# Two-layer 3x3 convolution with group norm: one pool of 25 row slots, layer 1 run from the last row to the first, 9 rows kept in HBM between the layers

## The chip, the cores and the metric

One core of one Trainium2 chip. The metric is the time of one execution on the device in microseconds; the kernel before takes 2763.25 us (median of 3 runs, 2760.35 to 2763.83). Everything is fp32.

## What is computed

The input is 8 images of 8 channels, 1024 x 1024. Two layers follow one another; each adds to its input a 3x3 convolution (8 to 8 channels, padding 1) of the group-normalised input:

```python
def _gn(v, G=4, eps=1e-5):          # moments over 2 channels x 1024 x 1024 of one image
    ...
    return ((g - m) / jnp.sqrt(s + eps)).reshape(v.shape)

x = x + _L0_conv_ref(_gn(x), L0_conv_weight, L0_conv_bias)
x = x + _L1_conv_ref(_gn(x), L1_conv_weight, L1_conv_bias)
```

So a layer can't begin on an image before the moments of its whole input are known: those of x for layer 0, those of y (the output of layer 0) for layer 1. An image is 32 MB, more than the core's on-chip memory.

## The kernel before, in words

**Rows.** The host lays an image out as 34 rows of 128 partitions x 2048 values (1 MB); rows 0 and 33 are the halo. One step convolves two neighbouring rows into one: step l of layer 0 (l = 0 to 32) takes x rows l and l+1 and gives y row l, in the slot of x row l; step k of layer 1 (k = 0 to 31) takes y rows k and k+1 and gives output row k. The moments' scale is folded into the weights `w_conv`, the mean into `out_bias` (group norm is never applied to the data). `convolve` gives a step to TensorE, into one of two PSUM tensors `acc0` and `acc1` by turns; ScalarE evicts it (`evict`, L448); `free(t)` makes TensorE wait for the eviction of the step two before.

**One image** is: a small strip step (`convolve_strip`, L802, the columns at the seams between blocks), 33 steps of layer 0, the moments of y, 32 steps of layer 1. VectorE takes the statistics (BN_STATS, four instructions a row): `count_y` of each y row in layer 0, and `count_x` (L534) of each x row of the *next* image, some in layer 0 and some in layer 1. `x_weights` and `y_weights` turn them into weights, with two small averages over the partitions on TensorE (`pilot_x`, `sum_x`, `pilot_y`, `sum_y`, L721), a root on ScalarE (L430), and `bias_x` / `bias_y` (L741) on TensorE.

**Storage.** 18 rows of an image (`CACHED`: three of every four, up to row 23) have a fixed place in `cache` through both layers. The other rows go through `ring`, 7 slots used by turns: the 16 other x rows for layer 0; 14 rows (kind "s") of the next image, loaded only to be counted; and 15 y rows, which ScalarE's queue stores to HBM in layer 0 (`store_y`, L459, tensor `layer_out`) and SyncE's queue loads again in layer 1 (`load_visit`, L336). The next image's 18 cached rows are loaded in layer 1 (`load_cached`, L344), each when the output row that was in its place is stored. Output rows are written over the y row of the step and stored (`store_out`, L464).

**What sets the order.** SyncE issues all loads in one order, worked out by `ring_plan`; before each it waits until the slot's last occupant is stored, counted or used, and what is behind it on SyncE waits too. ScalarE issues all stores, in program order. In layer 1 GpSimd writes two edge columns into each y row when it has landed (`set_edges`, L409, in row order; it counts `edged`, on which each step of TensorE waits), and ScalarE pads the image's first and last y row (`pad_y_top` L442, `pad_y_bottom` L435). In layer 0 GpSimd pads x rows 0 and 33 (`pad_x`).

## Time and profile before

| | us |
|---|---|
| median of 3 runs | 2763.25 |
| the profiled execution, its own time | 2771.43 |
| its span, first to last instruction | 2769.6 |
| TensorE (matmul) busy | 2335.7 (84%) |
| VectorE busy | 1393.2 (50%) |
| ScalarE busy | 1041.9 (38%) |
| DMA traffic | 933.67 MB, mean 337 GB/s |
| mean granted share of TensorE's clock | 0.941 |

Busy shares are means over the span. The page also cuts the span into 40 slices; an image lasts about five of them. Idle time in front of an engine is named with the instruction that ended it, but idle time of an engine that isn't the bound costs nothing.

### The profile page before, as it was taken

What the parts mean: (1) busy time and instruction counts of PE and PEld (TensorE: products, weight loads), DVE (VectorE), ACT (ScalarE), POOL (GpSimd) and SP (SyncE); (2) the same over time, 40 slices, a digit from 0 to 9 for tenths busy, and PEclk for the clock granted to TensorE, in tenths of its full rate; (3) what the DMA queues carried; (4) which work ended last, traced back from release to release, by engine and by line L of the source; (5) the groups of instructions that cost most, each with busy time, mean ns of one, the idle gap of its engine ahead of it and who ended that gap; (6) DMA issues with size and microseconds to landing.
All of it is one profiled execution on the core that took longest, in us unless ns stands there. A gap on an engine that the chain in (4) does not pass through costs nothing.

```text
span 2769.6 us, 107164 instructions
## 1 busy us (share of the span) xinstructions
PE 2335.7 (84%) x50816; PEld 956.2 (35%) x50816; DVE 1393.2 (50%) x2508; ACT 1041.9 (38%) x569; POOL 64.3 (2%) x310
## 2 busy tenths in 40 slices
PE   0498978989799896998969989699886998879898
PEld 0243423433234342333323333243332433324343
DVE  7886225943269332683327833287333873236500
ACT  0143433434234342443424434244342443334444
POOL 0000000000000000000000000000000000000000
PEclk9999999999899898999989999899998999989999
DMA  9667998689977899778997789967899778993787
GB/s 399 267 267 310 395 424 337 276 315 416 424 277 293 325 413 420 272 291 319 423 397 286 299 325 422 389 252 297 337 422 387 282 303 335 423 381 148 295 334 304
DMA packets 129030, 933.67 MB, mean 337 GB/s; under 512 B 14544, under 2 KB 14800, under 8 KB 15952
## 3 DMA queue, kind: packets, MB, share of 16 engines
q1 hardware_dynamic: 73728, 531.23, 48.3%
q10 hardware_dynamic: 54864, 395.58, 35.0%
q8 instruction: 398, 6.52, 0.9%
q14 instruction: 40, 0.33, 0.0%
HBM read 532.00 MB, written 394.76 MB: 335 GB/s over the span
## 4 chain that ended last, share of the span: by engine, by line
PE 64%; DMA 27%; DVE 5%; issue 2%; ACT 1%; POOL 0%; SPq 0%; ACTq 0%; POOLq 0%
PE acc L790 34%; PE acc L765 29%; DMA ring<-layer_out 12%; DMA out<-cache 5%; DMA ring<-x 3%; DMA out<-ring 3%; DMA layer_out<-ring 2%; DMA cache<-x 2%; DVE y_stats L534 2%; DVE s_stats L534 1%; ACT ring L448 1%; DVE y_stats L552 1%; DMA bias_in<-b 1%; PE acc L741 0%; PE acc L721 0%
## 5 line engine op out<-in xcount | busy, mean ns | idle before, releaser
L448 ACT ACTIVATE cache<-acc,out_bias 128x2048 f32<-128x2048 f32 x288 | 566.8, 1968 | 702.5 <-PE acc L765 391.9
L534 DVE BATCH_NORM_STATS2 y_stats<-cache 128x6 f32<-128x512 f32 x576 | 354.8, 681 | 846.4 <-DMA cache<-x 846.4
L790 PE MATMUL acc<-cache,w_conv 32*32 32x512 f32 (+1 forms) x18432 | 741.9, 601 | 30.7 <-issue 16.2
L448 ACT ACTIVATE ring<-acc,out_bias 128x2048 f32<-128x2048 f32 x232 | 456.5, 1968 | 801.9 <-PE acc L765 496.3
L790 PE MATMUL acc<-ring,w_conv 32*32 32x512 f32 (+1 forms) x14848 | 652.0, 662 | 125.4 <-POOL ring L409 72.9
L765 PE MATMUL acc<-cache,w_conv 32*64 32x512 f32 x9216 | 598.0, 606 | 15.4 <-issue 15.1
L765 PE MATMUL acc<-ring,w_conv 32*64 32x512 f32 x7424 | 509.2, 630 | 64.4 <-POOL ring L409 49.6
L790 PEld LDWEIGHTS acc<-cache,w_conv 32*32 32x32 f32 x18432 | 324.6, 103 | 387.5 <-issue 294.3
L790 PEld LDWEIGHTS acc<-ring,w_conv 32*32 32x32 f32 x14848 | 245.5, 108 | 443.2 <-issue 391.6
L552 DVE BATCH_NORM_STATS2 y_stats<-ring 128x6 f32<-128x510 f32 x480 | 294.9, 677 | 200.7 <-ACT ring L448 200.7
L552 DVE BATCH_NORM_STATS2 y_stats<-cache 128x6 f32<-128x510 f32 x576 | 353.9, 677 | 80.4 <-ACT cache L448 80.2
L765 PEld LDWEIGHTS acc<-cache,w_conv 32*64 32x64 f32 x9216 | 205.4, 134 | 378.1 <-issue 375.2
L765 PEld LDWEIGHTS acc<-ring,w_conv 32*64 32x64 f32 x7424 | 161.0, 138 | 385.0 <-issue 376.0
L534 DVE BATCH_NORM_STATS2 s_stats<-ring 128x6 f32<-128x512 f32 x448 | 274.3, 678 | 0.0
L721 PE MATMUL acc<-x_agg,const_t 128*128 128x1 f32 x16 | 3.1, 262 | 100.0 <-DVE x_agg L557 100.0
L721 PE MATMUL acc<-moments,const_t 128*128 128x2 f32 x32 | 8.6, 338 | 69.8 <-DVE moments L658 41.6
L409 POOL COPY ring<-edge_t 128x16 f32<-128x16 f32 x120 | 24.8, 207 | 1360.7 <-DMA ring<-layer_out 1264.9
L430 ACT ACTIVATE root<-minus_var 128x1 f32<-128x1 f32 x16 | 3.2, 200 | 139.6 <-DVE minus_var L591 139.6
L721 PEld LDWEIGHTS acc<-x_agg,const_t 128*128 128x128 f32 x16 | 2.6, 207 | 100.0 <-issue 100.0
L721 PEld LDWEIGHTS acc<-moments,const_t 128*128 128x128 f32 x32 | 7.4, 288 | 76.7 <-DVE moments L658 42.3
L395 POOL COPY ring<-mean_t 64x256 f32<-64x256 f32 x8 | 3.2, 394 | 1194.5 <-DMA ring<-x 1194.5
L435 ACT ACTIVATE ring<-ring,pad_t,const_t 64x257 f32<-64x257 f32 x8 | 4.7, 594 | 60.4 <-POOL ring L409 60.4
(68 smaller groups left out, 240.8 us busy)
## 6 DMA issues: line engine op xcount, KB each, us to landing
ring<-x SPq DMA_DIRECT2D x240, 1024.0 KB, 8.4
cache<-x SPq DMA_DIRECT2D x144, 1024.0 KB, 11.3
out<-cache ACTq DMA_DIRECT2D x144, 1024.0 KB, 11.1
layer_out<-ring ACTq DMA_DIRECT2D x120, 1028.0 KB, 7.4
ring<-layer_out SPq DMA_DIRECT2D x120, 1028.0 KB, 16.4
out<-ring ACTq DMA_DIRECT2D x112, 1024.0 KB, 9.9
x_strip<-strips SPq DMA_DIRECT2D x8, 272.0 KB, 5.1
const_t<-consts ACTq DMA_DIRECT2D x1, 429.5 KB, 3.4
```

What stands on the lines that cost most here:

```text
L395: nc.gpsimd.tensor_copy(place("x", b, XROWS - 1)[64:128, ROW - DUOS:ROW], mean_t[64:128, 0:1].broadcast_to([64, DUOS])).then_inc(x_padded, 1)
L409: nc.gpsimd.tensor_copy(slot[:, :, 0:PITCH:DUOS], edges[:, :, :, :, m].rearrange("p s a f -> p (a f) s")).then_inc(edged, 1)
L430: nc.scalar.activation(root[:, :], minus_var[:, :], ACT.Sqrt, scale=-1.0).then_inc(root_ready, 1)
L435: nc.scalar.activation(bottom, bottom, ACT.Identity, bias=pad_t[64:128, 1:2], scale=keep_mask[64:128, 1:2]).then_inc(y_bottom_padded, 1)
L448: return nc.scalar.activation(to, source, ACT.Identity, bias=out_bias[:, bias:bias + 1], scale=1.0)
L534: last = nc.vector.bn_stats(stats[:, at:at + 6], slot[:, j * BANK:(j + 1) * BANK])
L552: last = nc.vector.bn_stats(y_stats[:, (at + a) * 6:(at + a + 1) * 6], slot[:, a, :, 1:DUOS])
L721: return nc.tensor.matmul(to, avg_same, source, start=True, stop=True)
L765: last = nc.tensor.matmul(acc[t % 2][64 * half:64 * half + 64, a, :], w_conv[q, w + 64 * dt:w + 64 * dt + 64], moving, start=start and dt ...
L790: last = nc.tensor.matmul(to, w_conv[q, z:z + 32], moving, start=start and dt == 0, stop=not start and dt == 1, skip_group_check=True)
```

## The change

One tensor `slots` of 25 places replaces `cache` and `ring`. `wanted_loads` lists every load with the step at which it is wanted, `plan_stays` gives each, in that order, the slot that is free first; SyncE issues them in that order, each behind the wait for its slot's last occupant (`wait_free`). An image keeps all its x and y rows in their slots, but for y rows 0 to 8 (`SPILL`), which are stored in layer 0 and loaded again. Layer 1 runs from k = 31 to k = 0, and output row k goes to the slot of y row k+1. Of the next image, rows 16 to 32 are loaded for counting only ("visit", in layer 0); rows 0 to 15 are loaded once, in layer 1, counted there and kept. The first image keeps rows 0 to 24 and has 8 visits.

```diff
-CACHED = [m for m in range(1, 24) if m % 4]
-RING = 7
+SLOTS = 25
+KEPT = 16
+SPILL = 9
+def visited(b):
+    return range(kept(b), ROWS + 1)
+def visit_row(m):
+    return 1 + (m - KEPT) * 25 // (ROWS + 1 - KEPT)
+def wanted_loads():
...
+        for m in visited(b):
+            loads.append((clock(step_0(b - 1, visit_row(m))) - 4 if b else m - 400, "visit", b, m))
+        for m in range(XROWS):
+            if m >= kept(b):
+                at = clock(step_0(b, m - 1)) - 5
+            elif b:
+                at = clock(step_1(b - 1, ROWS - 1)) + 3 + 22 * m / KEPT
...
+        for m in range(SPILL):
+            loads.append((clock(step_1(b, m)) - 5, "y", b, m))
+    return sorted(loads)
...
+            def wait_free(stay):
+                if stay.kind == "visit":
+                    sp.wait_ge(x_counted, stat_number[stay.b, stay.m])
...
+                else:
+                    sp.wait_ge(*stored(stay))
+                    if stay.kind == "x" and stay.m < SPILL:
+                        sp.wait_ge(y_counted, row_count(stay.b, stay.m))
```

ScalarE: the last row of layer 0 is evicted in four quarters, so that VectorE can count the first quarter earlier; the bias wait moves to the head of each layer; the strip is evicted behind row 0; the pad of y row 0 now stands between the last two evictions of layer 1.

```diff
+                if l == ROWS:
+                    for a in range(UNITS):
+                        evict(to[:, a], source[:, a], 0).then_inc(evicted, 1)
...
-            for b in range(B):
-                evict_strip(b)
...
+                act.wait_ge(bias_ready, 2 * b + 1)
                 for l in range(YROWS):
...
+                    if l < SPILL:
+                        store_y(b, l)
+                    if l == 0:
+                        evict_strip(b)
...
+                for k in reversed(range(ROWS)):
+                    if k == 0:
+                        pad_y_top(b)
+                    if k == 1 and b + 1 < B:
+                        take_root(x_chain, chain_x(b + 1) + 12)
+                    evict_out(b, k)
+                    store_out(b, k)
```

TensorE: the strip (96 small matmuls, now 8 over all 128 partitions) and `bias_x` come behind step 0 of layer 0. The next image's pilot is averaged in front of the third step of layer 1, its moments in front of the last but one.

```diff
                 for l in range(YROWS):
...
+                    if l == 0:
+                        t = step_strip(b)
+                        free(t)
+                        bias_x(b)
+                        pe.wait_ge(x_padded, 3 * b + 2)
+                        convolve_strip(t)
...
+                for k in reversed(range(ROWS)):
...
+                    if k == ROWS - 3 and b + 1 < B:
+                        pilot_x(b + 1)
+                        pe.wait_ge(x_chain, chain_x(b + 1) + 2)
+                    if k == 0:
+                        pe.wait_ge(y_top_padded, b + 1)
+                    if k == 1 and b + 1 < B:
+                        sum_x(b + 1)
+                        pe.wait_ge(x_chain, chain_x(b + 1) + 13)
```

VectorE: `count_y` of the row before comes ahead of the visits of a step; `x_statistics` (all that turns the next image's counts into weights) stands behind `y_weights`. At the start eight small additions to `w_part` and one reduction go.

**SyncE, layer 1 of the first image.** The loads before; "ring" loads of `layer0_out` are y rows, "cache" loads are x rows of the next image:

```order
L336 DMA ring<-layer0_out 128x2056 [waits ring_stored2,y_counted,ring_stored5]
L344 DMA cache<-x 128x2048 [waits cache_stored3]
L344 DMA cache<-x 128x2048 [waits cache_stored4]
L344 DMA cache<-x 128x2048 [waits cache_stored5]
L336 DMA ring<-layer0_out 128x2056 [waits ring_stored5,y_counted,ring_stored6]
L344 DMA cache<-x 128x2048 [waits cache_stored6]
```

And now, from the 10th of these loads on:

```order
L373 DMA slots<-x 128x2048 [waits slot_stored7]
L373 DMA slots<-x 128x2048 [waits slot_stored6]
L371 DMA slots<-layer0_out 128x2056 [waits slot_stored16,slot_stored5]
L373 DMA slots<-x 128x2048 [waits slot_stored4]
L371 DMA slots<-layer0_out 128x2056 [waits slot_stored15,slot_stored3]
L373 DMA slots<-x 128x2048 [waits slot_stored2]
L371 DMA slots<-layer0_out 128x2056 [waits slot_stored14,slot_stored1]
```

Eleven x rows of the next image come first, then 9 y rows and 5 x rows mixed; each waits for the store of one output row, in the order in which the output rows are made.

**VectorE, layer 0 of the first image, first steps.** `y_stats` are counts of y rows and of the strip, `s_stats` counts of the next image's rows. Before:

```order
L552 BN_STATS y_stats<-ring 128x6 x3
L534 BN_STATS s_stats<-ring 128x6 [waits ring_landed1]
L534 BN_STATS s_stats<-ring 128x6 x3
L552 BN_STATS y_stats<-cache 128x6 [waits evicted]
L552 BN_STATS y_stats<-cache 128x6 x3
L534 BN_STATS s_stats<-ring 128x6 [waits ring_landed3]
```

Now:

```order
L566 BN_STATS y_stats<-slots 128x6 x3
L555 BN_STATS y_stats<-y_strip 128x6 [waits evicted]
L555 BN_STATS y_stats<-y_strip 128x6 x3
L545 BN_STATS s_stats<-slots 128x6 [waits slot_landed8]
L545 BN_STATS s_stats<-slots 128x6 x3
L566 BN_STATS y_stats<-slots 128x6 [waits evicted]
L566 BN_STATS y_stats<-slots 128x6 x3
L545 BN_STATS s_stats<-slots 128x6 [waits slot_landed9]
```

On SyncE the loads for which these visits wait now stand behind the store and the count of y rows of the same image (slots 8, 9 and 10 held x rows 0, 1 and 2):

```order
L378 DMA x_strip<-strips 128x1056
L373 DMA slots<-x 128x2048 [waits y_counted,slot_stored8]
L373 DMA slots<-x 128x2048 [waits y_counted,slot_stored9]
L373 DMA slots<-x 128x2048 [waits y_counted,slot_stored10]
```

Before, SyncE's loads at that place waited for counts of the image's own start only (`[waits x_counted] x7`).

**ScalarE, from the end of layer 1 to layer 0 of the next image.** Before:

```order
L435 ACTIVATE ring<-ring,pad_t,const_t 64x257 [waits edged]
L448 ACTIVATE ring<-acc0,out_bias 128x2048 [waits conv_done,bias_ready]
L464 DMA out<-ring 128x2048 [waits evicted]
L430 ACTIVATE root<-minus_var 128x1 [waits x_chain]
L448 ACTIVATE ring<-acc1,out_bias 128x2048 [waits conv_done,bias_ready]
L464 DMA out<-ring 128x2048 [waits evicted] x2
L448 ACTIVATE y_strip<-acc0,out_bias 128x2x66 [waits conv_done,bias_ready] x2
L448 ACTIVATE ring<-acc1,out_bias 128x8x256 [waits conv_done,bias_ready]
```

Now:

```order
L443 ACTIVATE root<-minus_var 128x1 [waits x_chain]
L459 ACTIVATE slots<-acc0,out_bias 128x2048 [waits conv_done]
L492 DMA out<-slots 128x2048 [waits evicted]
L455 ACTIVATE slots<-slots,pad_t,const_t 64x257 [waits edged]
L459 ACTIVATE slots<-acc1,out_bias 128x2048 [waits conv_done]
L492 DMA out<-slots 128x2048 [waits evicted]
L459 ACTIVATE slots<-acc0,out_bias 128x8x256 [waits conv_done,bias_ready]
L488 DMA layer0_out<-slots 128x2056 [waits evicted]
L459 ACTIVATE y_strip<-acc1,out_bias 128x2x66 [waits conv_done]
```

The pad (L455), for which TensorE's last step of layer 1 waits, stands directly behind the eviction of the step before it; the first row of the next image comes ahead of the strip.

## Rows read from the trace of the kernel before

**Rows 1.** The page: span, and traffic in 40 equal slices
```profile
span 2769.6 us, 107164 instructions
...
GB/s 399 267 267 310 395 424 337 276 315 416 424 277 293 325 413 420 272 291 319 423 397 286 299 325 422 389 252 297 337 422 387 282 303 335 423 381 148 295 334 304
```
**Rows 2.** Timeline of ScalarE, evictions of steps: start us, us, what
```profile
115.47 1.97 ACT L448 ACTIVATE ring<-acc,out_bias 128x2048 f32<-128x2048 f32 x1 [4.47 <-PE acc L765]
...
448.48 1.97 ACT L448 ACTIVATE ring<-acc,out_bias 128x2048 f32<-128x2048 f32 x1 [3.36 <-PE acc L765]
...
588.38 1.97 ACT L448 ACTIVATE ring<-acc,out_bias 128x2048 f32<-128x2048 f32 x1 [4.63 <-PE acc L765]
...
603.10 1.97 ACT L448 ACTIVATE ring<-acc,out_bias 128x2048 f32<-128x2048 f32 x1 [6.48 <-PE acc L790]
...
772.71 1.97 ACT L448 ACTIVATE ring<-acc,out_bias 128x2048 f32<-128x2048 f32 x1 [4.92 <-PE acc L765]
...
786.70 1.97 ACT L448 ACTIVATE ring<-acc,out_bias 128x2048 f32<-128x2048 f32 x1 [10.91 <-PE acc L765]
...
791.60 1.97 ACT L448 ACTIVATE cache<-acc,out_bias 128x2048 f32<-128x2048 f32 x1 [2.94 <-PE acc L790]
...
799.61 1.97 ACT L448 ACTIVATE cache<-acc,out_bias 128x2048 f32<-128x2048 f32 x1 [1.95 <-PE acc L790]
...
2479.09 1.97 ACT L448 ACTIVATE ring<-acc,out_bias 128x2048 f32<-128x2048 f32 x1 [3.36 <-PE acc L765]
...
2762.35 1.97 ACT L448 ACTIVATE ring<-acc,out_bias 128x2048 f32<-128x2048 f32 x1 [5.28 <-PE acc L765]
```
**Rows 3.** Stretches: length, busy PE, PEld, DVE, ACT, POOL; PEclk, DMA share, GB/s
```profile
603.00:773.00 170.00, 145.04 (x2982) 54.73 (x2967) 48.88 (x84) 61.98 (x34) 4.55 (x24) 0.93 0.96 391
...
640.00:740.00 100.00, 84.44 (x1742) 31.42 (x1744) 29.67 (x48) 35.43 (x18) 3.19 (x18) 0.95 1.01 423
```
**Rows 4.** DMA queues, 640 to 740 us (q1 loads, q10 stores): packets, MB, share
```profile
q1 hardware_dynamic: 3122, 22.79, 54.3%
q10 hardware_dynamic: 2660, 19.30, 46.0%
```
**Rows 5.** Waits, 603 to 773 us: us in total, times, longest
```profile
POOL ring L409 <- DMA ring<-layer_out: 161.4, 12, 42.7
```
**Rows 6.** Chain of waits near the end, where nothing else is loaded
```profile
2732.61 4.00 DMA out<-ring
...
2736.62 8.88 DMA ring<-layer_out
```
**Rows 7.** Chain of waits, layer 0 of images 0 and 3
```profile
227.32 10.37 DMA layer_out<-ring
...
238.09 13.08 DMA ring<-x
...
1232.14 7.86 DMA ring<-x
```
**Rows 8.** Timeline at the turns between the layers
```profile
597.01 2.01 PE L765 MATMUL acc<-ring,w_conv 32*64 32x512 f32 x16
...
772.45 0.83 PE L741 MATMUL acc<-scaled,w_sum 128*128 128x1 f32 x6
...
773.32 0.22 DVE L617 TENSOR_SCALAR out_bias<-acc,bias_in 128x3 f32<-128x3 f32 x1 [4.10 <-PE acc L741]
...
2754.48 0.59 ACT L435 ACTIVATE ring<-ring,pad_t,const_t 64x257 f32<-64x257 f32 x1 [3.91 <-POOL ring L409]
```
**Rows 9.** Timeline of VectorE in layer 0 of image 1, counts of one row each
```profile
457.96 2.46 DVE L534 BATCH_NORM_STATS2 s_stats<-ring 128x6 f32<-128x512 f32 x4
460.33 2.45 DVE L552 BATCH_NORM_STATS2 y_stats<-cache 128x6 f32<-128x510 f32 x4
```
**Rows 10.** Groups by line and form, VectorE's longest aggregate (mean ns behind the busy time)
```profile
L623 DVE BATCH_NORM_AGGREGATE y_agg<-y_stats 128x2 f32<-128x606 f32 x8 | 22.7, 2832 | 0.0
```
**Rows 11.** Timeline of VectorE in the first image's start
```profile
19.09 1.69 DVE L514 TENSOR_TENSOR w_part<-w_part,w_base 32x32 f32<-32x32 f32 x8
```

491 lines of the change are left out of this document (217 added, 274 removed).

## The prediction, on record before the changed kernel ran

> **What bounds the kernel now.** I read the traffic in slices first [rows 1]. It swings with the images: two slices in five near 420 GB/s, the others at 270 to 340. The evictions on ScalarE then say which stage is which [rows 2]. Where nothing disturbs them, two steps take 8.01 us (791.60 to 799.61): 4.0 us a step, the pace of TensorE. Image 1 shows the stages. Layer 0, first to last eviction, 448.48 to 588.38: 139.9 us for 32 steps, 128 at full pace. Turn to layer 1: 14.7. Layer 1, 603.10 to 772.71: 169.6 us for 31 steps, 124 at full pace. Turn to the next image, to 786.70: 14.0. Image 1 to image 7 is six periods, 448.48 to 2479.09, so 338.4 us each.
>
> Layer 1 is where the time is. TensorE is busy 145 of its 170 us and the clock granted is 0.93; in its middle the DMA engines are full, 423 GB/s [rows 3], loads with 54% and stores with 46% of them [rows 4]. GpSimd waits 161 us for y rows from HBM [rows 5], and TensorE for GpSimd. A row of 1.049 MB at 424 GB/s is 2.47 us. Layer 1 moves 32 output rows, 15 y rows and 18 x rows: 65 x 2.47 = 161 us. So layer 1 is bound by traffic, layer 0 by TensorE with one stall, in which a store and the load behind it (10.4 and 13.1 us) stand in the chain [rows 7], and the turns by dependent small instructions.
>
> **Traffic, image by image.** Before: 34 x rows, 14 counted rows, 15 y rows out and in, 32 output rows, 110 in all, 272 us. After: 34, 17, 9 + 9 and 32: 101, 250 us. Layer 1 falls from 65 rows to 57, layer 0 rises from 14 + 16 + 15 = 45 to 17 + 18 + 9 = 44 (one fewer). That is the gain: the period can come down to what TensorE needs, if each row comes at its time. I now go through the stages of a period.
>
> **Layer 1 (term C, last minus first eviction).** Call its first matmul time 0. The first step runs at half clock after the turn: 597.01 to 603.10, 6.1 us [rows 8, 2]; later steps 4.0. Eviction takes 1.97, so the first output store goes out at 8.1, and alone it takes 4.0 [rows 6]: done at 12.1. From there each load waits for one store, 1 to 1, and both queues are full. y row 0 is the 24th load behind that store, and 24 more stores lie beside the loads: 48 x 2.47 = 119 us, and about 2.5 for issue and landing and the ramp: 133.5. TensorE would want it at 6.1 + 30 x 4.0 = 126. y row 1 lands two rows (5 us) sooner, 128.6, wanted at 122. So step k = 1 starts at 129 and ends at 133. Then ScalarE evicts it (2.0), pads y row 0 (0.6, [rows 8]) and only then may k = 0 start: 136, ended 140. Before, the pad stood two evictions earlier. C = 140 - 6.1 = 134, with 1.5 more for steps that run at the lower clock after a wait: **136**, against 169.6. Bounds: 127 if the loads are never late (124 and the pad's 2.7); 143 if a row costs what it does over the whole of layer 1 before (170/65 = 2.6 us). I take the middle, nearest to the 423 GB/s of the saturated rows [rows 3]. The next image's x row 15 lands at 117; its count (2.5, [rows 9]), an aggregate (under 2.8, [rows 10]) and the sums end by 125, ahead of y row 1: hidden by it. If the y rows were early, this would hold the last but one step instead, up to 3 us.
>
> **Turn to the next image (term D).** The first step of layer 0 needs only weights and a padded x row 0, both ready during k = 0, so TensorE goes straight on: 4.0. Its eviction now waits for the bias: `bias_x` 0.83 and 0.22 on VectorE [rows 8]. D = **5.4**, against 14.0. Floor 4.0; ceiling 14, if the wait for the last y row fell here again.
>
> **Layer 0 (term A).** The second step waits for that late eviction: 6.1 from eviction to eviction; strip (under 1.4 us, at most what it was), its eviction and its count lie beside it. Then 31 x 4.0. The traffic: at the start of layer 0 about 5.5 output rows are still to be stored, then 9 y rows; beside these 14.5 stores as many loads pass, by 14.5 x 2 x 2.47 = 72 us, and the other 19 by 119. x row 33 is wanted at 132, row 26 at 104 and landed at about 104. So the stage is just not bound by traffic; I put 2.5 us of stall. VectorE counts 17 + 33 rows of 2.37 us [rows 9], 42 of them in the first 25 steps: 100 us in 100, no lead but no loss. A = 6.1 + 124 + 2.5 = **132.6** against 139.9. Bounds 130 and 142 (the stage as it was and 2).
>
> **Turn to layer 1 (term B).** In quarters the eviction ends some 0.8 later but VectorE's last count begins with one quarter left (0.6) instead of four (2.5): 14.7 - 1.1 = **13.6**. Bounds 12.5 and 15.5.
>
> **First image.** Its loads for the second image have no lead. Visit 16 takes the slot of x row 0, so it waits for y row 0's store and count; visit 17 waits for the count of y row 1, which stands behind the count of visit 16 on VectorE, and so on for four rows. Each turn costs a load and two counts. A load alone: between 4.0 (a store alone [rows 6]) and 7.9 [rows 7]; I take 5.5, so 10.6 a turn. Visit 16 lands at about 18 us, visit 19 at 49; 40 counts of 2.37 remain to y row 31, and 2.8 for the aggregate: 150, where TensorE is done with row 31 at 132. The moments come **12** us later than they would (6 to 22). Nothing else waits long: SyncE and the x rows behind the counts have 8 to 13 steps of lead, and x row 33 costs 0.5.
>
> **Start and end.** Eight small additions go (1.7 us, [rows 11]) and the strip is out of the way; one bias more is waited for: first eviction at 113.5, against 115.47. Image 7 loads nothing for a next image, so C = 124 + 2.7 = 126.7 and A = 130.1. From the last eviction to the end 7.3 (2762.35 to 2769.6 [rows 1, 2]).
>
> **Sum.** Period: 132.6 + 13.6 + 136 + 5.4 = 287.6, six of them 1725.6. Image 0: 133.1 + 13.6 + 12 + 136 + 5.4 = 300.1. Image 7: 130.1 + 13.6 + 126.7 = 270.4. 113.5 + 300.1 + 1725.6 + 270.4 + 7.3 = 2417 us of span. The profiled execution took 1.8 more than its span and was 8.2 above the median: 2417 + 1.8 - 8.2 = **2411 us**.
>
> **A rule weighed.** The saturated stretch moves 423 GB/s, reads and writes together [rows 3]. The Trainium skill (DMA: Bandwidth & Descriptors, Where 436 GB/s comes from) says that for transfers between HBM and the core's memory the HBM side, about 358 GB/s per core, binds. By that figure, which would be an estimate, a row is 2.93 us, layer 1 some 21 us and layer 0 some 10 us longer, the total near 2620. This case's trace doesn't agree, 423 against 358.
>
> **Rivals.** *(1) Early y rows.* If the loads get more than the stores' pace (they had 54% [rows 4]), or the planner's order hides them, C is 127: 7 x 9 less, 2348 us. Against it: no load can go out before its store is done, and 48 rows x 2.47 don't fit in 114 us. 0.10.
> *(2) Layer 0 bound by traffic.* The stores left over from layer 1 meet visits, x rows and y stores; a stall like that of before (row 28, with store and load of 10 and 13 us [rows 7]) comes back: 8 us per image and C at its upper bound, 2411 + 6 x 8 + 7 x 5 = 2494. For it: landings and wants at 104 us are equal. 0.27.
> *(3) Slower than before.* The first image's chain (load, two counts, 10.6 us per visit) runs in every image: 17 x 10.6 = 180 and 8 counts of 2.4, layer 0 at 199 instead of 133: 6 x 66 more, 2807 us. It decides at the lead of the visits: by my figures visit 16 lands 10 us before VectorE asks for it, so it takes output stores that lag 10 us more than I have, and later visits that depend on rows of their own image, which the plan gives only to visit 26. 0.03.
> *(4) A mix that saves less*, for instance x row 15's moments late and the clock low through layer 1, 2515 to 2600: 0.08.
> The forecast, within 2370 to 2460, has 0.52.
>
> **How the numbers follow.** The range must take in rival 2 and the bounds of C; it leaves out half of rival 1, rivals 3 and 4: 2355 to 2515. Faster than before by more than 0.2% (what a measurement can tell from no change): all but rival 3 and a little, 0.96. Within 0.2%: 0.01. Slower: 0.03.
>
> **What would show it.** In the changed kernel's trace: traffic 101 rows an image (about 850 MB); layer 1 some 136 us from first to last eviction, full pace in its first 20 steps and waits for GpSimd only in the last four; a gap of some 3 us between the last two steps of layer 1 in every image, image 7 too; 5.4 us between the last eviction of an image and the first of the next; in image 0 VectorE waiting for loads in the first 50 us and the turn to layer 1 some 12 us longer than in the others. The forecast is wrong if layer 0 shows stalls of more than 5 us in images 1 to 6, or layer 1 waits before its 25th step.

## The result, and the profile after

| | before | after |
|---|---|---|
| median of the runs | 2763.54 (4 runs, 2760.35 to 2769.90) | 2612.59 (4 runs, 2611.78 to 2617.27) |
| span of the profiled execution | 2769.6 | 2610.0 |
| TensorE (matmul) busy | 2335.7 (84%) | 2321.9 (89%) |
| DMA traffic | 933.67 MB | 850.20 MB |
| mean granted share of TensorE's clock | 0.941 | 0.974 |

The ratio is 0.9455, with a 95% interval of 0.9434 to 0.9475: faster, by 151 us. The prediction was 2411, range 2355 to 2515. The direction is right; the size is wrong, and the time lies outside the range by 98 us. Of the 352 us that I expected, 201 didn't come.

First the page after. These rows answer to [rows 1]: the traffic in 40 slices, and the queues. The traffic is the 850 MB of the prediction, and the slices at 420 and above are now many more (an image is five of them).

```profile
span 2610.0 us, 105265 instructions
...
GB/s 399 219 364 161 288 422 424 413 99 371 423 423 378 101 400 423 421 331 132 414 422 419 262 201 423 423 422 178 289 423 424 417 109 353 423 417 153 76 353 238
...
q1 hardware_dynamic: 68976, 498.53, 47.2%
q10 hardware_dynamic: 47952, 344.92, 31.9%
q8 instruction: 394, 6.46, 0.9%
...
PE 81%; DVE 11%; issue 3%; DMA 3%; ACT 2%; ACTq 0%; POOL 0%; SPq 0%; DVEq 0%
PE acc L804 44%; PE acc L779 37%; DVE y_stats L566 4%; DVE s_stats L545 2%; DVE y_stats L545 2%; ACT slots L459 2%; DMA slots<-x 1%; DMA out<-slots 1%; DMA bias_in<-b 1%; DMA slots<-layer_out 1%; PE acc L755 0%; PE acc L735 0%; DVE y_agg L642 0%; DMA layer_out<-slots 0%; DVE minus_var L605 0%
```

The chain that ended last is TensorE with 81% and DMA with 3%: the kernel isn't held up by rows that come late. Yet by the prediction TensorE should have been done 193 us sooner. The prediction's own terms say where, read from ScalarE's evictions as in [rows 2]:

| span of the profile, us | predicted | measured |
|---|---|---|
| first eviction | 113.5 | 113.0 |
| A, layer 0, images 1 to 6 | 132.6 | 142.6 to 145.9, mean 144.0 |
| B, turn to layer 1, images 1 to 6 | 13.6 | 15.4 to 15.9 |
| C, layer 1, images 1 to 6 | 136 | 147.2 to 151.2, mean 149.3 |
| D, turn to the next image | 5.4 | 4.9 to 5.6 |
| image 0: A, B, C | 133.1, 25.6, 136 | 136.3, 26.4, 147.3 |
| image 7: A, B, C | 130.1, 13.6, 126.7 | 137.9, 15.1, 138.6 |
| last eviction to the end | 7.3 | 6.7 |

The differences add up to the whole: A 79 us (3.2 + 68.3 + 7.8), C 103 us (11.3 + 79.9 + 11.9), B 14 us, D, start and end -4; 193 in all, 2417 to 2610. So two stages are wrong, and both in every image.

Image 2 shows how, in the timeline of ScalarE (start us, us, what, [idle before <-releaser]): the stage at its start, in the middle of layer 0, at its end, and in layer 1.

```profile
741.36 1.97 ACT L459 ACTIVATE slots<-acc,out_bias 128x2048 f32<-128x2048 f32 x1 [2.95 <-DVE out_bias L631]
...
794.86 1.97 ACT L459 ACTIVATE slots<-acc,out_bias 128x2048 f32<-128x2048 f32 x1 [2.02 <-PE acc L804]
799.40 1.97 ACT L459 ACTIVATE slots<-acc,out_bias 128x2048 f32<-128x2048 f32 x1 [2.58 <-PE acc L779]
803.64 1.97 ACT L459 ACTIVATE slots<-acc,out_bias 128x2048 f32<-128x2048 f32 x1 [2.27 <-PE acc L804]
809.50 1.97 ACT L459 ACTIVATE slots<-acc,out_bias 128x2048 f32<-128x2048 f32 x1 [3.90 <-PE acc L779]
...
868.68 1.97 ACT L459 ACTIVATE slots<-acc,out_bias 128x2048 f32<-128x2048 f32 x1 [2.12 <-PE acc L779]
872.60 1.97 ACT L459 ACTIVATE slots<-acc,out_bias 128x2048 f32<-128x2048 f32 x1 [1.96 <-PE acc L804]
876.69 1.97 ACT L459 ACTIVATE slots<-acc,out_bias 128x2048 f32<-128x2048 f32 x1 [2.12 <-PE acc L779]
880.61 1.97 ACT L459 ACTIVATE slots<-acc,out_bias 128x2048 f32<-128x2048 f32 x1 [1.96 <-PE acc L804]
```

At the end of layer 0 two steps take 8.0 us (872.60 to 880.61). In the middle three take 14.6 (794.86 to 809.50), 4.9 each, and they are uneven: 4.5, 4.2 and 5.9. In the middle of layer 1, images 1 to 6, 38% of the steps take under 4.2 us, as in quiet stretches, and 32% over 5, the longest 7.6. So it is single steps that are held up, not every step that is slower. Nothing but TensorE is named as what ScalarE waited for. The stretches of image 2 (length, busy PE, PEld, DVE, ACT, POOL; PEclk, DMA share, GB/s) say what differs:

```profile
750.00:830.00 80.00, 76.27 (x1616) 32.41 (x1617) 69.31 (x116) 33.42 (x17) 0.00 (x0) 1.00 1.01 422
845.00:875.00 30.00, 30.00 (x736) 13.20 (x728) 25.99 (x41) 15.38 (x8) 1.46 (x2) 1.00 0.28 107
905.00:1045.00 140.00, 130.66 (x2786) 53.01 (x2786) 41.73 (x77) 58.83 (x31) 2.62 (x12) 1.00 0.99 405
```

A step is 96 matmul instructions (and as many weight loads, PEld). 80 us hold 1616 of them, 4.75 us a step; 30 us at 107 GB/s hold 736, 3.9 us a step; in layer 1 it is 4.8 again. The clock is granted in full in all three. So TensorE needs some 18 to 20% more time where the DMA engines are full, at the same clock, and (next view, the waits of layer 1 of image 2: engine, line, what it waited for, us in total, times, longest) with no row to wait for:

```profile
POOL slots L422 <- DMA slots<-layer_out: 138.8, 9, 74.0
DVE y_stats L545 <- DMA slots<-x: 81.9, 15, 12.2
...
PEld acc L779 <- issue: 42.1, 111, 1.8
PEld acc L804 <- issue: 40.9, 72, 4.0
```

GpSimd and VectorE wait for rows; TensorE's own waits are all "issue", a time in which nothing that the profile shows held it (short ones of these are there in quiet stretches too). That is the thing to explain.

### The profile page after: what moved, and what is told of

It is laid out like the page before. It is cut to its first block, busy times and chain, and to the rows that moved or that the text cites. A ratio compares the mean times of both kernels' runs of the same rounds, so it can differ in the third digit from the quotient of the medians.

```text
span 2610.0 us, 105265 instructions
## 1 busy us (share of the span) xinstructions
PE 2321.9 (89%) x50176; PEld 976.1 (37%) x50176; DVE 1386.6 (53%) x2499; ACT 1045.8 (40%) x593; POOL 63.0 (2%) x309
## 2 busy tenths in 40 slices
DMA packets 117358, 850.20 MB, mean 326 GB/s; under 512 B 13248, under 2 KB 13504, under 8 KB 14656
## 4 chain that ended last, share of the span: by engine, by line
PE 81%; DVE 11%; issue 3%; DMA 3%; ACT 2%; ACTq 0%; POOL 0%; SPq 0%; DVEq 0%
PE acc L804 44%; PE acc L779 37%; DVE y_stats L566 4%; DVE s_stats L545 2%; DVE y_stats L545 2%; ACT slots L459 2%; DMA slots<-x 1%; DMA out<-slots 1%; DMA bias_in<-b 1%; DMA slots<-layer_out 1%; PE acc L755 0%; PE acc L735 0%; DVE y_agg L642 0%; DMA layer_out<-slots 0%; DVE minus_var L605 0%
## 5 line engine op out<-in xcount | busy, mean ns | idle before, releaser
L459 ACT ACTIVATE slots<-acc,out_bias 128x2048 f32<-128x2048 f32 (+1 forms) x544 | 1026.7, 1892 | 1393.8 <-PE acc L779 721.2
L804 PE MATMUL acc<-slots,w_conv 32*32 32x512 f32 (+1 forms) x33280 | 1269.3, 604 | 58.0 <-issue 53.5
L779 PE MATMUL acc<-slots,w_conv 32*64 32x512 f32 x16640 | 1061.3, 609 | 48.9 <-issue 26.3
L804 PEld LDWEIGHTS acc<-slots,w_conv 32*32 32x32 f32 x33280 | 584.5, 103 | 723.5 <-issue 573.9
L566 DVE BATCH_NORM_STATS2 y_stats<-slots 128x6 f32<-128x510 f32 x1056 | 647.6, 678 | 196.8 <-ACT slots L459 196.4
L779 PEld LDWEIGHTS acc<-slots,w_conv 32*64 32x64 f32 x16640 | 367.0, 133 | 702.4 <-issue 672.1
L545 DVE BATCH_NORM_STATS2 y_stats<-slots 128x6 f32<-128x512 f32 x516 | 316.6, 679 | 576.4 <-DMA slots<-x 576.4
L545 DVE BATCH_NORM_STATS2 s_stats<-slots 128x6 f32<-128x512 f32 x508 | 311.4, 677 | 25.1 <-DMA slots<-x 25.1
L422 POOL COPY slots<-edge_t 128x16 f32<-128x16 f32 x264 | 44.4, 207 | 1317.5 <-DMA slots<-layer_out 1029.7
L637 DVE BATCH_NORM_AGGREGATE y_agg<-y_stats 128x2 f32<-128x606 f32 x8 | 22.7, 2832 | 0.0
## 6 DMA issues: line engine op xcount, KB each, us to landing
slots<-x SPq DMA_DIRECT2D x399, 1024.0 KB, 14.6
slots<-layer_out SPq DMA_DIRECT2D x72, 1028.0 KB, 11.3
```

Of the source, the lines that this page charges most:

```text
L422: nc.gpsimd.tensor_copy(slot[:, :, 0:PITCH:DUOS], edges[:, :, :, :, m].rearrange("p s a f -> p (a f) s")).then_inc(edged, 1)
L459: return nc.scalar.activation(to, source, ACT.Identity, bias=out_bias[:, bias:bias + 1], scale=1.0)
L545: last = nc.vector.bn_stats(stats[:, at:at + 6], slot[:, j * BANK:(j + 1) * BANK])
L566: last = nc.vector.bn_stats(y_stats[:, (at + a) * 6:(at + a + 1) * 6], slot[:, a, :, 1:DUOS])
L637: nc.vector.bn_aggr(y_agg[:, 1, :], y_stats[:, at_early * 6:at_late * 6]).then_inc(y_chain, 1)
L779: last = nc.tensor.matmul(acc[t % 2][64 * half:64 * half + 64, a, :], w_conv[q, w + 64 * dt:w + 64 * dt + 64], moving, start=start and dt ...
```

## The experiments

Two theories. **F (feeding)**: TensorE's instructions themselves come from memory by DMA, on queue q8 ("instruction"), 394 packets of 16384 bytes in the trace. TensorE executes 50176 weight loads and as many matmuls; divided by 256 that is 392, so a packet holds 256 instructions and a step of 192 instructions needs three quarters of one. (Two runs below with more instructions bear it out: e2 with 133632 has 523 packets, f1 with 125312 has 491.) If these packets come late when the DMA engines are full, TensorE runs dry. **M (contention)**: the traffic slows the matmuls themselves, for instance at the on-chip memory that both use.

The trace of after speaks for F. TensorE's timeline in layer 1 of image 2 (columns as above), and beside it q8's packets of that time and the gaps between weight loads:

```profile
955.03 4.36 PE L804 MATMUL acc<-slots,w_conv 32*32 32x512 f32 x116
960.32 1.08 PE L804 MATMUL acc<-slots,w_conv 32*32 32x512 f32 x12 [0.92 <-issue]
...
973.81 4.35 PE L804 MATMUL acc<-slots,w_conv 32*32 32x512 f32 x114
978.82 1.08 PE L804 MATMUL acc<-slots,w_conv 32*32 32x512 f32 x14 [0.66 <-issue]
```

```
packet of q8, start (us), ns     gap between two weight loads, from (us), length
951.64  882
958.12  934                      958.38  1.94
964.34  934
970.54  922
976.59  960                      977.15  1.68
982.96  964
```

A packet every 6.2 us; at 4.0 us a step one every 5.3 is needed. That 6.2 x 0.75 = 4.7 us, the pace measured, proves nothing by itself: whatever makes the steps 4.7 us long, three quarters of a packet go with each. The gaps say more. They end 1.2 us and more after a packet has come (958.38 + 1.94 = 960.32, the packet's end 959.05; 978.83 and 977.55). Over the whole trace there are 103 gaps over 1.15 us without a semaphore, and 83% of them end 1.2 to 1.7 us after the end of a packet; by chance some 8% would. The gaps over 0.5 us add up to 1.58 us a step in the stretch at 422 GB/s (750 to 830 us) and to 0.95 in a quiet one (f2 below, 720 to 800 us): 0.63 of the 0.73 us that a step is longer there. The packets themselves take about 1 us whether the engines are full or not; if they are what is missing, it is their start that is late.

The weight loads between the gaps are no slower. These are the groups of layer 1 of image 2 in after, and of the same stretch in the quiet f2 (busy us, mean ns, idle before): 103 and 131 ns in both.

```profile
L804 PEld LDWEIGHTS acc<-slots,w_conv 32*32 32x32 f32 x1856 | 33.3, 103 | 44.0 <-issue 35.7
L779 PEld LDWEIGHTS acc<-slots,w_conv 32*64 32x64 f32 x928 | 19.4, 131 | 39.3 <-issue 38.3 <-DVE mean_t L628 0.7 <-DVE x_pilot L575 0.3
```

```profile
L804 PEld LDWEIGHTS acc<-slots,w_conv 32*32 32x32 f32 x1694 | 29.5, 103 | 28.1 <-issue 20.0
L779 PEld LDWEIGHTS acc<-slots,w_conv 32*64 32x64 f32 x896 | 18.2, 131 | 32.9 <-issue 32.3 <-DVE mean_t L628 0.7
```

A coincidence in time isn't a cause, so it was put to the chip.

### The traffic away (f2), or part of it (e3, f3)

```diff
-act.dma_start(out[b, k], x_view(y_place(b, k + 1)))
+act.dma_start(out[b, k, :, 0:ROW // 8], y_place(b, k + 1)[:, 0:ROW // 8])     # f2, f3; e3: ROW // 2
-sp.dma_start(x_view(slot), x[stay.b, stay.m])
+sp.dma_start(slot[:, 0:ROW // 8], x[stay.b, stay.m, :, 0:ROW // 8])           # f2 alone, mid likewise
```

**f2.** 

> Every row load and row store moves 256 of its 2048 columns, one eighth of the traffic; the instructions of the five engines are as they were (the rest of each row is left out, so the sums are not the convolution's). Control for both theories: if the traffic is what slows the steps, layer 0 comes to 132 to 133 us from first to last eviction (143 now), layer 1 to 127 to 128 (149 now), every step 4.0, and the blocks of instructions come every 5.3 us. If the steps of 4.7 us are TensorE's own, of the new layout or the clock, both stay at 143 and 149.

**e3.** 

> The changed kernel with only half of each output row stored (the first 1024 of 2048 columns; the rest of the output is left out). Layer 1 then moves 41 rows' worth instead of 57, 101 us of traffic in 128: the queues are no longer full. Both theories: steps of 4.0 to 4.2 us in layer 1, 127 to 131 us instead of 147 to 151, and no output rows left over for layer 0, so 133 to 140 there instead of 143; total 2430 to 2500. If layer 1 keeps steps of 4.7 us, the traffic is not what slows them and both fall.

**f3.** 

> Only 256 of 2048 columns of each output row are stored (the rest of the output is left out); loads and spilled rows are whole. Layer 1 then moves 25 + 4 rows of 2.47 us, 72 us of its 128, share about 0.55; layer 0 moves what it did but for the stores left over. If the share of the DMA engines decides, layer 1 comes to 127 to 129 (149 now, 143 to 153 with half the output), layer 0 stays at 140 to 143. If loads alone slow the fetch, whatever the share, layer 1 stays above 140.

f2 took 2402.98 us, span 2401.0. (It also clears all slots at the start, so its first eviction is at 138.5, 25.5 us late; without that it would be some 2375 us of span.) A is 130.5 in every image, C 132.2 (129.1 in image 7), and behind the first two steps of a stage, and ahead of the last two of layer 1, every step is 3.9 or 4.1:

```profile
720.00:800.00 80.00, 80.00 (x1931) 34.94 (x1923) 79.39 (x134) 39.28 (x21) 0.00 (x0) 1.00 0.19 56
860.00:970.00 110.00, 109.43 (x2618) 47.93 (x2592) 37.38 (x63) 54.73 (x28) 2.64 (x12) 1.00 0.23 68
```

1931 matmuls in 80 us against 1616. So the slow steps come from the traffic, by F or by M; TensorE's order and layout have no part in them. With half the output stored (e3, 2579.73 us) layer 1 of images 1 to 6 still took 140.7 to 153.7 us (129.7 in image 7), with an eighth (f3, 2497.49 us) 130.9 to 139.3. The stretches of layer 1 of image 2, e3 and then f3:

```profile
905.00:1040.00 135.00, 126.66 (x2736) 51.19 (x2724) 40.70 (x72) 56.72 (x31) 2.63 (x12) 0.99 0.92 334
```

```profile
880.00:1000.00 120.00, 118.39 (x2786) 51.53 (x2786) 41.70 (x76) 57.82 (x31) 2.65 (x12) 1.00 0.78 280
```

Both expectations were missed (127 to 131, 127 to 129). Steps as slow as e3's, its expectation says, would speak against the traffic altogether; f2 has settled that it is the traffic, so what was wrong was to think that a share under 1 is harmless. f3's share came out at 0.76 and not 0.55. Over the 27 steps in the middle of layer 1, images 1 to 6, the evictions and the packets give:

| | share of the DMA engines | us a step | us from one packet of q8 to the next |
|---|---|---|---|
| after | 1.0 | 4.71 | 6.2 |
| e3 | 0.93 | 4.62 | 6.1 |
| f3 | 0.76 | 4.18 | 5.6 |
| f2 | 0.23 | 4.01 | 5.3 |

(The last column is 4/3 of the one before it, as it must be by any theory.) In f3 it looks even less like a slower engine: 77% of these steps are under 4.2 us, and here and there one is up to 2.7 longer; gaps over 1.15 us between weight loads number 103 in after, 91 in e3, 57 in f3 and 17 in f2. That is how a supply that runs dry now and then looks, not how slower matmuls would.

### More instructions (e2, f1)

e2 cuts 16 of a step's 48 matmul calls in two halves (a matmul call is four instructions, 256 in a step; the halves' sums in PSUM aren't the convolution's). f1 puts two waits that are long over in front of each call; in the program one of each two is folded into the matmul, so 48 instructions are added to a step's 192 (24960 more in the trace, for 520 steps):

```diff
+for _ in range(2):
+    pe.wait_ge(consts_landed, 16 * 5)
 last = nc.tensor.matmul(...)
```

**e2.** 

> The changed kernel with 16 of the 48 matmuls of a step cut into two of half the width: the same columns through TensorE, but 256 instead of 192 instructions per step (one block of 256 a step instead of 0.75). Theory F: in the stretches with full DMA queues a step takes as long as a block, 6.2 to 6.4 us (layer 1 about 195 us), against 4.7; in the last ten steps of layer 0, where the queues are half empty, 4.0 to 4.3. Theory M: steps as before in both stretches, 4.7 and 4.0, up to 0.3 more for the extra weight loads.

**f1.** 

> TensorE's program gets two more waits in front of each of a step's 48 matmul calls, on a semaphore that is long past its value; the compiler folds one of each two into the matmul, so 48 instructions of their own come to a step's 192, 240 in all. The work on data and the traffic stay. Theory F (in full traffic TensorE's instructions arrive at one block of 256 in some 6.2 us): 240/256 x 6.2 = 5.8 us a step where the traffic is full, C (first to last eviction of layer 1, 149 now) = 31 x 5.8 = 180, and the steps at the end of layer 0, with little traffic, 4.0 to 4.6. Theory M (full traffic slows the matmuls themselves): the waits cost their own issue time at most, as in the steps with little traffic, so full stretches are 4.7 to 4.9 us a step and C 149 to 155. If the waits' own cost is large, the light steps show it, and the ratio of full to light tells: about 1.35 by F, 1.17 by M.

e2 took 3237.75 us: 6.15 us a step in the middle of layer 1, near F's 6, and not 4.7. But the light steps, expected at 4.0 to 4.3, took 5.0 to 5.1, so the extra instructions cost 1 us themselves, and M has to be reckoned from there: its share of the DMA engines is 0.92, at which e3's steps were 15% longer, so 5.8. F has a packet each 6.2 us at that share and needs one a step: 6.2. That leans to F, by 0.35 us worked out afterwards, and isn't enough against this form of M; against another form it decides, as the next section shows. The stretches of e2 are the middle of layer 1 of image 2 and the light end of layer 0 of image 3 (a step has 128 matmul instructions here, so they give 5.98 and 4.99 us a step):

```profile
1140.00:1220.00 80.00, 72.95 (x1712) 42.24 (x1697) 22.25 (x36) 27.37 (x14) 1.04 (x5) 1.00 0.91 350
```

```profile
1440.00:1470.00 30.00, 30.00 (x770) 18.96 (x763) 17.46 (x26) 11.72 (x6) 1.06 (x1) 1.00 0.01 3
```

In e2's trace 139 gaps between weight loads are over 1.15 us, and some 90% of them end 1.2 to 1.7 us after a packet.

f1 took 3735.49 us: 6.6 us a step in light stretches and 6.7 in the middle of layer 1, so a wait costs TensorE 0.054 us ((6.6 - 4.0) / 48). At 6.6 us for 240 instructions it wants a packet each 7.0 us, more seldom than the 6.2 at which they come; that light and full steps are nearly alike fits F, but TensorE was bound by the waits, and M could hide behind them. Both were built on a guess at what an instruction costs, and the guess was wrong.

### The same instructions, slower matmuls (h1)

So the other way round: keep instructions, traffic and results, and make the matmuls slower. In each step five of the 32 matmuls of `to_one` are moved directly behind the one that uses the same part of TensorE and of PSUM, so that, as I reckoned, the two can't overlap. The light steps went from 4.0 us to 5.25.

```diff
+PAIRS = ((0, 0, 0), (0, 2, 0), (0, 3, 1), (1, 1, 0), (1, 3, 0))
...
+order = [(dt, du, a, half) for dt in range(2) for du in range(2) for a in range(UNITS) for half in range(HALVES)]
+for du, a, half in PAIRS:
+    order.remove((1, du, a, half))
+    order.insert(order.index((0, du, a, half)) + 1, (1, du, a, half))
+for dt, du, a, half in order:
```

> In every step, 5 of to_one's 32 matmuls stand directly behind the one that uses the same part of TensorE and of PSUM, so that the pairs run one after the other; instructions (192 a step), traffic and results are the same, and a step takes s > 4.0 us of TensorE where the traffic is light (I expect 5 to 6.5; the light steps at the end of layer 0 show it). Theory F (in full traffic one block of 256 instructions in some 6.2 us): 192/256 x 6.2 = 4.7 us a step are fed, less than s, so full stretches take s too, and nearly no step is longer: A and C are 32 and 31 times s plus 3 to 6. Theory M (traffic slows the matmuls themselves, 4.7 for 4.0, 17%): full stretches take 1.17 s, so C is some 0.17 x 31 x s = 29 us (at s = 5.5) above 31 s. If s stays under 4.8 the run tells nothing.

It took 3038.29 us. Two steps take 10.5 us (5.6 + 4.9), 5.25 each; F says that a step is fed in 4.7, so none should be longer in traffic; M says 6.2. The stretches: the end of layer 0 without traffic, and the middle of layer 1 with full traffic.

```profile
980.00:1011.00 31.00, 31.00 (x575) 14.70 (x569) 17.73 (x26) 11.21 (x7) 1.46 (x2) 1.00 0.01 3
...
1080.00:1143.00 63.00, 63.00 (x1154) 30.23 (x1144) 19.78 (x32) 23.60 (x12) 0.83 (x4) 1.00 1.00 400
```

And its evictions on ScalarE in each, at the same cadence to 0.01 us:

```profile
994.56 1.97 ACT L460 ACTIVATE slots<-acc,out_bias 128x2048 f32<-128x2048 f32 x1 [2.96 <-PE acc L780]
1000.16 1.97 ACT L460 ACTIVATE slots<-acc,out_bias 128x2048 f32<-128x2048 f32 x1 [3.63 <-PE acc L807]
1005.09 1.97 ACT L460 ACTIVATE slots<-acc,out_bias 128x2048 f32<-128x2048 f32 x1 [2.96 <-PE acc L780]
```

```profile
1091.52 1.97 ACT L460 ACTIVATE slots<-acc,out_bias 128x2048 f32<-128x2048 f32 x1 [2.96 <-PE acc L780]
1097.13 1.97 ACT L460 ACTIVATE slots<-acc,out_bias 128x2048 f32<-128x2048 f32 x1 [3.64 <-PE acc L807]
1102.06 1.97 ACT L460 ACTIVATE slots<-acc,out_bias 128x2048 f32<-128x2048 f32 x1 [2.96 <-PE acc L780]
```

18.5 matmuls a us at 3 GB/s (575 / 31) and 18.3 at 400 GB/s (1154 / 63). A is 170.9 in images 1 to 6, C 170.5 to 170.9, where the kernel after scatters over 4; gaps over 1.15 us between weight loads fell from 103 to 13. So traffic doesn't make each matmul slower, and M as it was written falls.

h1 alone leaves one form of M standing, which I hadn't set up: that full traffic puts a ceiling on the data that TensorE can read, at after's pace of 4.7 us a step. h1, at 5.25, would lie under it and lose nothing either. e2 rules that out. It passes the same columns a step as after (its extra weight loads read 32 columns where a matmul reads 256 or 512) and takes 5.0 to 5.1 us where the traffic is light, so under such a ceiling it would take 5.1 in full traffic; it took 6.15. What after and e2 have in common in traffic is the number of instructions: 192 in 4.71 us and 256 in 6.15 are 41 and 42 a us. h1 needs 37 and loses nothing. With the gaps that end behind the packets, that leaves the supply: where TensorE asks for its instructions more slowly than they come, the traffic costs it nothing.

The 6.2 us between packets is a mean and no fixed beat: in the middle of layer 1 single intervals run from 4.0 to 7.9 us in after, and from 4.0 to 10.9 in h1.

### Can the packets be brought sooner? (e1, g1, g2)

**e1**: each row as two transfers of half its columns, in packets of 4 KB.

```diff
+for n in range(2):
+    part = slice(n * width, (n + 1) * width)
+    queue.dma_start(to[:, part], source[:, part]).then_inc(done, 16)
```

> The changed kernel with each row's load and store issued as two DMAs of half the columns (4 KB per partition instead of 8), the same bytes. Halved DMAs halve that wait: blocks at 5.3 us again, steps of 4.0 us in the full stretches too, layer 1 some 136 us instead of 147 to 151 (then bound by traffic as I predicted), layer 0 some 133 instead of 143, total near 2460. Theory M (the transfers slow the matmuls' own reads in the on-chip memory, or the traffic itself is the bound): the same bytes at the same rate, so no change within 10 us, 2600 to 2620.

**g1**: SyncE issues the stores too.

```diff
+def store(to, source, t, stay):
+    sp.wait_ge(evicted, evictions(t))
+    sp.dma_start(to, source).then_inc(slot_stored[stay.slot], 16)
```

> All row stores are issued by SyncE too, in one order with its loads (a load stands three steps behind the step that frees its slot), so that two rings of data transfers become one; bytes and engines' work are the same. If a block of instructions has to wait for its turn between the two rings of data, one ring fewer lets it through sooner: blocks every 5.3 to 5.6 us in full traffic, C (layer 1, first to last eviction, 149 now) 138 to 142, A (143 now) 134 to 137. If the share of the DMA engines alone decides, all stays at 143 and 149. If SyncE's waits in one order cost more than that (a store behind a load that waits), TensorE waits for rows and the waits name DMA slots<-x or slots<-layer_out: slower than 2612.

**g2**: one load under way at a time.

```diff
 def load(stay, before):
+    if before:
+        sp.wait_ge(*landed(before))
```

> SyncE waits for a load to land before it issues the next, so that one load at most is under way (two or three now, beside some three stores). If the depth of the queues decides how late a block of instructions comes, blocks come every 5.3 to 5.8 us and A falls from 143 to 134 to 138. If the share decides, A stays at 143. Either way the loads lose some 2 us of latency each where they are many; in layer 1 (25 loads and 32 stores in 150 us) that is hidden if a load takes 5 to 6 us, and C stays at 145 to 150; y rows that come late would show as waits of GpSimd and TensorE at the end of layer 1.

e1: 2620.07 us, 0.9469 of before (0.9441 to 0.9497), A 143 to 145, C 148 to 154, in the middle of layer 1 a packet of q8 each 6.1 to 6.4 us: no change. That is what M had forecast for e1. The reason that F gave there for the lateness, that a packet stands behind a whole row's packets in each of the two queues, is refuted; F itself rests on e2, h1 and the gaps. g1: 2610.96 us, A 143 to 146, C 146 to 151, a packet each 6.2 to 6.3: no change. So neither the size of the data packets nor the number of data rings decides how late an instruction packet starts. g2: 3236.52 us; the loads one by one became the bound (the page's chain, by engine and by line):

```profile
DMA 78%; PE 14%; DVE 5%; ACT 1%; issue 1%; SPq 0%; POOL 0%; ACTq 0%; POOLq 0%
DMA slots<-x 64%; DMA slots<-layer_out 12%; PE acc L807 7%; PE acc L782 6%; DVE y_stats L569 2%; DVE s_stats L548 1%; DMA out<-slots 1%; ACT slots L462 1%; PE acc L738 0%; PE acc L758 0%; SPq L369 0%; DMA layer_out<-slots 0%; DVE x_agg L595 0%; DVE y_stats L548 0%; POOL slots L411 0%
```

A load beside stores took 6.1 us from issue to landing (median, 700 to 800 us), for my 5 to 6, and whether a shallower queue helps the packets can't be read from it. What it is in full traffic that makes them late stays open.

### The two steps of mine that could be tested alone (e4, e5), and both (g3)

```diff
-return KEPT if b else SLOTS                    # e5, g3
+return KEPT if b else 21
...
-if k == 0:                                     # e4, g3
-    pad_y_top(b)
 if k == 1 and b + 1 < B:
     take_root(x_chain, chain_x(b + 1) + 12)
+if k == 1:
+    pad_y_top(b)
```

**e4.** 

> The changed kernel with the pad of y row 0 on ScalarE ahead of the last but one eviction of layer 1 instead of behind it. My step of the sum: TensorE's last step of layer 1 no longer waits for an eviction and the pad, so the last interval between evictions falls from 7.4 to 8.9 us to about 5, in image 7 from 10.1 to about 4; 8 times about 3.5, total 28 us less, 2582. Rival: y row 0 lands too late, then the eviction behind the pad waits too and nothing is gained (within 8 us).

**e5.** 

> The first image keeps rows 0 to 20 at its start, not 0 to 24, with 12 rows counted ahead, so that four slots are free and the first four visits of image 1 don't wait for stores and counts of image 0. My step in the prediction: the turn of image 0 to layer 1 falls from 26.4 to 15.5 us, VectorE no longer waits for loads in the first 50 us; the start costs 4 more loads of counted rows (4 x 2.47 = 10 us) only if it is bound by loads. Sum: between -11 and 0, about 2600 us. The rival, that the turn is late in image 0 for its own reason (weights, pads): 26 stays.

**g3.** 

> The two gains together, pad of y row 0 ahead of the last but one eviction (2591.2 alone) and 21 rows kept in image 0 (2605.1 alone) against 2612.6: if they add up, 2612.6 - 21.4 - 7.5 = 2584 us, between 2578 and 2592, and faster than both kernels. If the first image's gain is lost to the traffic of image 1, 2591.

**The pad.** e4 took 2591.17 us, 21 less. In after, the last two steps of layer 1 of image 2 look like this on TensorE, and the stretches behind it show the granted clock (next to last but two):

```profile
1040.42 2.35 PE L804 MATMUL acc<-slots,w_conv 32*32 32x512 f32 x64
1045.89 3.71 PE L804 MATMUL acc<-slots,w_conv 32*32 32x512 f32 x64 [3.12 <-issue]
1049.53 3.70 PE L779 MATMUL acc<-slots,w_conv 32*64 32x512 f32 x64
```

```profile
1043.00:1046.00 3.00, 0.11 (x15) 0.14 (x26) 0.00 (x0) 2.38 (x2) 0.00 (x0) 0.95 1.04 431
1046.00:1049.00 3.00, 3.00 (x64) 0.95 (x63) 0.00 (x0) 0.00 (x0) 0.00 (x0) 0.50 1.02 429
```

The gap is 3.1 us, the 3 that I had; but behind it the clock is at half, 1.2 GHz, for the first three microseconds, and the step takes longer. From the last but one eviction of layer 1 to the last it is 7.4 to 10.1 us instead of 7.0, and in the quiet f2 10.1 to 10.2 (9.0 in image 7). e4 has 4.1 to 5.3. I expected 28 us of it and got 21. These last intervals alone gave 32; layer 0 took 5 of it back, the turns to layer 1 took 3, and the rest of layer 1 some 2. Why they did was not tested.

**The first image.** e5 took 2605.09. Its turn of image 0 fell from 26.4 to 16.0, and in after and e5 VectorE's timeline shows why: in after (first row) the first counts of the next image wait for their rows, in e5 (last row) they don't.

```profile
125.71 2.48 DVE L545 BATCH_NORM_STATS2 s_stats<-slots 128x6 f32<-128x512 f32 x4 [7.75 <-DMA slots<-x]
```

```profile
116.72 2.45 DVE L545 BATCH_NORM_STATS2 s_stats<-slots 128x6 f32<-128x512 f32 x4
```

Layer 0 and layer 1 of that image gave 2.5 and 2.3 us back, at more traffic. That leaves 5.6 of the 10.4, and the first eviction came 1.2 sooner; the whole time fell by 7.5 us, one run against a median whose runs lie 5.5 apart.

**Both.** g3: median 2576.26 us (6 runs, 2572.14 to 2583.88), 0.9309 of before, interval 0.9283 to 0.9335, the fastest kernel here. 2584 was expected if they add up, between 2578 and 2592; it is 36 us under after where the two alone make 29. They add up at least, and where the other 7 come from was not looked into.

## Why the prediction was wrong

**The step that failed** is one that I never worked out: "Then 31 x 4.0" in A, "later steps 4.0" in C. I took the pace of TensorE from steps in light traffic (791.60 to 799.61) [rows 2] and used it wherever nothing would be waited for. The price of full traffic on the supply of instructions is 4.7 for 4.0. A hint of it stood in the profile of before: in [rows 3] the stretch at 423 GB/s has TensorE busy 84.44 us for 1742 matmuls, 48.5 ns each, against 41.5 in the quieter stretch shown below (80.00 for 1928); the granted clock of 0.95 would make 43.7 of the 41.5. I put the idle 16 us down to waits for GpSimd and y rows [rows 5], which were there as well, and didn't look at the busy time. In after's trace TensorE waits for a y row once in images 1 to 6, 0.3 us. Against the quiet f2 the two layers of the eight images are 221 us longer, and that is the traffic's price; f2 itself came in below my sum, which had allowed for late rows.

The prediction named its own sign, "full pace in its first 20 steps" of layer 1: they had 4.7.

**The reasoning on traffic** went wrong with it. I asked whether a stage is bound by traffic or by TensorE, and took the larger. 101 rows in 288 us is a share of 0.87, and at such a share the two aren't apart: the change took 9 of 110 rows away, but it also drew the rest together, so that in the first two thirds of layer 0 of image 2, where the kernel before moved 270 GB/s and TensorE did 1928 matmuls in 80 us (the row below), the kernel after moves 422 GB/s and does 1616.

```profile
797.00:877.00 80.00, 80.00 (x1928) 35.55 (x1920) 74.09 (x125) 39.28 (x21) 0.00 (x0) 1.00 0.68 270
```

**Term A** (132.6, measured 144.0). Without heavy traffic it is 130.5 (f2), my 130.1 for image 7. The 2.5 us of stall that I had put in for late rows isn't seen as a wait; 13.5 us of traffic's price are there instead. My bound of 142 came from "the stage as it was and 2" and missed by 2. The stage is longer than it was: before, images 1 to 6 took 141.1 on average (138.3 to 146.0), after 144.0.

**Term C** (136, measured 149.3). Quiet 132.2 (f2): 124, 6.1 for the pad with the slow clock behind it, 1.1 for the moments in front of the last but one step, 0.7 in the second step. The rows' arrival, which I had made the bound, wasn't: the stores follow TensorE, which was slower, and so did the loads behind them. GpSimd's last three edges in image 1 came 5.1 us apart, as I had it (two rows), but the last at 726.7, 13 us later than I had it. 17 us are the traffic's price.

**Term B** (13.6, measured 15.6). The quarters gain nothing. VectorE's timeline after:

```profile
885.11 0.83 DVE L642 BATCH_NORM_AGGREGATE y_agg<-y_stats 128x2 f32<-128x150 f32 x1
...
887.05 0.15 DVE L658 TENSOR_SCALAR y_part<-y_part 128x1 f32<-128x1 f32 x1
887.13 2.46 DVE L566 BATCH_NORM_STATS2 y_stats<-slots 128x6 f32<-128x510 f32 x4
```

The eviction begins at 884.70 and its first quarter is there at 885.3, but VectorE is in the moments of the rows before until 887.13. The count ends 4.9 us after the eviction's start, before 4.5. I had looked at what the last count waits for, not at what VectorE has to do ahead of it. Another 0.7 is in the first step of layer 1 of image 2, 6.8 us from its first matmul (893.74) to its eviction (900.58), against 6.1 [rows 2, 8]; in image 1 it is 6.5.

**What held.** Traffic (850.20 MB for "about 850"). The first eviction (113.0 for 113.5). D, 4.9 to 5.6 for 5.4. But the 14.0 against which I set it is the turn behind image 1 alone; before, the seven turns took 6.4 to 15.3, 10.6 on average, so the gain is 5.5 us a turn. The change is worth most in layer 1: images 1 to 6 took 170.6 on average before and take 149.3, 21 us less. The first image's visits: waits of 7.8, 6.8, 7.5 and 3.1 us of VectorE in the first 50 us, the turn 26.4 for 25.6, and taken away by e5. The pad's gap of 3 us in every image, image 7 too. The chances: no rival takes 2612.6 in. Rival 4 (2515 to 2600) ends nearest, but its example, a clock that is low through layer 1, isn't there: in layer 1 of image 2 the clock granted is 1.00. Rival 2 (2494) has TensorE waiting for rows, which isn't seen either.

**The rule weighed.** The prediction set the 358 GB/s of the Trainium skill (DMA: Bandwidth & Descriptors, Where 436 GB/s comes from) against 423 measured. By that figure it would be 2620, close to what came; but the traffic after still runs at 422 and 405 GB/s in its full stretches, so the nearness is chance. A rule that bears on the true cause stands elsewhere: the Trainium skill (Runtime: NRT & Kernel Launch, Instruction fetch mechanics) says that instructions are streamed in blocks of 16 KiB (256 of them), by a DMA queue that the sequencer drives, and that crossing from one to the next is mostly hidden. This case's trace agrees with the blocks (16384 bytes, 394 of them, for 100352 instructions, which make 392) and has nothing against their being hidden in light traffic (3.9 us a step at 107 GB/s); in full traffic it doesn't agree, 4.75.

## What to carry to other kernels

An engine's pace in a quiet stretch isn't its pace in a full one. Before a change that packs transfers more densely, take the time of a step from the stretch of the trace with the traffic that the change will bring, and count the engine's instructions per us: a fully unrolled program on TensorE with some 48 instructions a us needs about 3 GB/s of instructions (48 x 64 bytes), and here they came late when the DMA engines were full. And when an edit moves a small operation into the last gap between two steps, reckon the idle time and, behind it, the step at the lower clock.

## What the runs showed of the hardware that I had not expected

- TensorE's instructions come in packets of 16384 bytes, 256 instructions. With the DMA engines full they came every 6.2 us, which feeds 41 instructions a us; in the quiet f2 TensorE took one every 5.3 us, with steps of 3.9 and 4.1. The packets' own time is 1.0 us in the one and 1.1 in the other. Data packets of 4 KB (e1) or one data ring (g1) left it at 6.1 to 6.4.
- The loss sets in below full use: steps of 4.71, 4.62, 4.18 and 4.01 us at shares of 1.0, 0.93, 0.76 and 0.23 (after, e3, f3, f2).
- Matmuls as such are not slowed by 400 GB/s of traffic at the pace of h1 ( 18.3 a us with it, 18.5 without; 5.26 us a step in the middle of layer 1, 5.25 in the light steps).
- What full traffic bounds is the number of instructions: 41 a us in after (192 in 4.71 us) and 42 in e2 (256 in 6.15 us), with the same columns a step.
- A semaphore wait that is long over costs TensorE 0.054 us (f1: 6.6 for 4.0 us, 48 more instructions), more than the average instruction of a step takes (4.0 / 192 = 0.021).
- 3.1 us of idle time on TensorE were followed by a granted clock of 0.50 (1.2 GHz) for the next 3 us (after, 1046 to 1049 us).
